# Reordering the ends of a fused vision kernel: weight pieces and constants at the start, tile choice, scatters, adds and combine weights in the last turn

## What was changed

- The last turn's VectorE does picks 27 to 43 (the choice of the 27 last tiles) in one go right behind pick 26; its GpSimd issues scatters 1 to 7 right behind scatter 0, ahead of all its adds.
- The first `fate` of the last tiles no longer waits for the last turn's scaled groups and landed adds.
- Pieces 2 to 6 are loaded right behind the first patches, ahead of the constants; attention's constants, `w_o` among them, go ahead of the loads of pieces 7 to 11. ScalarE splits pieces 7 to 9 ahead of the first embedding's steps. TensorE's wait ahead of attention asks for the low parts of pieces 0 to 3, not of all 12.

```diff
+LAST_BEHIND = {("pick", 26): [("pick", k) for k in PICK_NUMBERS if k > 26],
+               ("scatter", 0): [("scatter", n) for n in range(1, 8)]}
+HURRIED = [step for steps in LAST_BEHIND.values() for step in steps]
...
             def turn(u):
-                for name, *args in order:
-                    p = turn_of((name, *args), u)
-                    if exists(p, name, *args):
+                for step in order:
+                    name, *args = step
+                    p = turn_of(step, u)
+                    if exists(p, name, *args) and not (turn_is(p, LAST) and step in HURRIED):
                         steps[name](p + 1 if name in EMBEDDING else p, *args)
+                    if turn_is(p, LAST):
+                        for hurried, *at in LAST_BEHIND.get(step, ()):
+                            steps[hurried](p, *at)
...
@@ sync, before_attention
-                for i in range(2, ATTN_PIECES + FFN_STAGES):
-                    load_piece(i)
                 const(s_attn_const, gn[:, GN_IN, :], a["gn_wb"])
                 const(s_attn_const, rot_tab[:, :, :], a["c_rot"])
-                for i in range(ATTN_PIECES + FFN_STAGES, 2 * len(PIECES)):
-                    load_piece(i)
                 const(s_attn_const, mask[:, :, :], a["c_mask"])
                 const(s_attn_const, heads64[:, :], a["c_heads"])
                 const(s_attn_const, w_o[:, :, :], a["w_o"])
+                for i in range(ATTN_PIECES + FFN_STAGES, 2 * len(PIECES)):
+                    load_piece(i)
@@ sync, load
                     "a p c t -> (a p) c t")).then_inc(s_patch, 16)
+                if not later(p):
+                    for i in range(2, ATTN_PIECES + FFN_STAGES):
+                        load_piece(i)
@@ scalar
             nc.scalar.activation(ident[:, :], swap[:, 0, 0:P], ACT.Copy).then_inc(s_ident, 1)
+            for i in range(ATTN_PIECES + FFN_STAGES, ATTN_PIECES + 2 * FFN_STAGES):
+                split_piece(i)
             def before_attention():
-                for i in range(ATTN_PIECES + FFN_STAGES, 2 * len(PIECES)):
+                for i in range(ATTN_PIECES + 2 * FFN_STAGES, 2 * len(PIECES)):
                     split_piece(i)
@@ vector, fate
-                    if not turn_is(p, 2):
-                        dve.wait_ge(s_scaled_y, routed(LAST if turn_is(p, FLUSH) else p - 1, GROUPS - 1))
-                        dve.wait_ge(s_add, 16 * tiles_done(LAST if turn_is(p, FLUSH) else p - 1, TILES - 1))
+                    if not turn_is(p, 2) and not turn_is(p, FLUSH):
+                        dve.wait_ge(s_scaled_y, routed(p - 1, GROUPS - 1))
+                        dve.wait_ge(s_add, 16 * tiles_done(p - 1, TILES - 1))
@@ tensor, before_attention
-                pe.wait_ge(s_wlo, 2 * len(PIECES))
+                pe.wait_ge(s_wlo, ATTN_PIECES)
```

## What the kernel has to compute

```python
h = tok(x, W, b, class_token, pos_embed)           # (64, 197, 192), patches of 768 values
h = concatenate([h, txt], axis=1)                  # (64, 229, 192)
h = h + attn(layernorm(h))                         # 6 heads, dqk 128, dv 64, xPos, causal decay mask,
                                                   # group norm over (dv, T), silu gate, Wo
xt = layernorm(h).reshape(-1, 192)
w, idx = gate(xt)                                  # softmax, best 2 of 4 groups, then best 2 of 8 experts
per_expert = einsum(g(xt @ W1 + B1, xt @ W3 + B3), W2) + B2
h = h + routed(per_expert, w, idx) + shared_ffn(xt)
```

## Baseline

| | before |
|---|---|
| median of 3 runs | 2603.39 us |
| profiled execution, time | 2602.28 us |
| profiled execution, span | 2600.5 us |
| PE busy | 2248.6 us (86%) |
| ACT busy | 1588.0 us (61%) |
| DVE busy | 1583.2 us (61%) |
| POOL busy | 1310.1 us (50%) |
| PE busy, 20 to 40 us and 40 to 60 us | 6.13 and 7.79 us of 20 |
| PE busy, 2450 to 2500 us and 2500 to 2550 us | 28.03 and 35.21 us of 50 |
| granted clock in those two late stretches | 0.67 and 0.70 of full speed |

### One profiled run, no edit

The page is one execution under the profiler, slowest core; times in us unless marked ns, Lnnn a source line. Parts: engine busy times, 40 slices in busy tenths (PEclk is TensorE's granted clock), DMA queues, the critical chain, the costliest instruction groups (busy, mean ns, idle before and its releaser), DMA issues. The chain is left out here.

```text
span 2600.5 us, 50823 instructions
## 1 busy us (share of the span) xinstructions
PE 2248.6 (86%) x12886; PEld 1962.9 (75%) x12886; DVE 1583.2 (61%) x4999; ACT 1588.0 (61%) x3904; POOL 1310.1 (50%) x1154
## 2 busy tenths in 40 slices
PE   4789999889999998999899899999999898987564
PEld 3678878778888877888788788778788777876453
DVE  4556667666667667666666666666667667664221
ACT  3446666666666666666666666666666666664232
POOL 1244555655555555665555555665555555654233
PEclk7899999999999999999999999999999999998576
DMA  6301222222212222222212222222212222211222
GB/s 168 83 29 52 56 56 50 51 59 58 56 39 51 54 54 49 52 59 58 56 37 53 55 53 50 53 59 58 56 39 51 54 54 48 53 39 41 58 47 28
DMA packets 161393, 141.44 MB, mean 54 GB/s; under 512 B 20188, under 2 KB 154525, under 8 KB 161342
## 3 DMA queue, kind: packets, MB, share of 16 engines
q1 hardware_dynamic: 113630, 89.85, 12.9%
q0 software_dynamic: 47712, 50.98, 11.3%
HBM read 78.56 MB, written 65.91 MB: 56 GB/s over the span
## 5 line engine op out<-in xcount | busy, mean ns | idle before, releaser
L805 POOL TENSOR_TENSOR swap<-swap,rot_tab 128x458 f32<-128x458 f32 x384 | 452.3, 1223 | 209.5 <-ACT swap L926 202.8
L838 POOL DMA_INDIRECT slots<-x2row,index x254 | 251.9, 992 | 602.6 <-DVE heads L1398 472.5
L849 POOL DMA_INDIRECT out<-hb,tile_id x217 | 358.8, 1653 | 229.7 <-ACT hb L1062 102.8
L1173 DVE TENSOR_TENSOR qk<-psA,rot_tab 128x458 f32<-128x458 f32 x384 | 242.7, 632 | 215.3 <-ACT swap L926 208.5
L1180 DVE TENSOR_TENSOR qk<-qk,swap 128x458 f32<-128x458 f32 x384 | 274.7, 729 | 63.3 <-POOL swap L805 62.0
L925 ACT ACTIVATE swap<-psA 64x458 f32<-64x458 f32 x384 | 211.7, 551 | 127.5 <-DVE qk L1180 104.6
L1536 PE MATMUL psF<-w_tok,patch 128*128 128x192 f32 (+1 forms) x1536 | 258.9, 329 | 4.6 <-DMA patch<-in_patches 4.6
L1536 PEld LDWEIGHTS psF<-w_tok,patch 128*128 128x128 f32 (+1 forms) x1536 | 253.6, 179 | 5.5 <-DMA patch<-in_patches 5.3
L1731 PE MATMUL psF<-w,gT 97*128 (+1 forms) x744 | 182.6, 367 | 84.8 <-ACT gT L1055 51.0
L1041 ACT ACTIVATE hb<-psF 128x384 f32<-128x384 f32 x202 | 94.2, 466 | 230.0 <-PE psF L1524 183.2
L1604 PE MATMUL psA<-qk 128*128 128x229 f32 x768 | 220.5, 369 | 2.6 <-DVE prob L1187 2.6
(11 more groups left out here) (250 smaller groups left out, 5984.6 us busy)
## 6 DMA issues: line engine op xcount, KB each, us to landing
patch<-in_patches SPq DMA_DIRECT2D x32, 1176.0 KB, 6.5
xt<-slots SPq DMA_DIRECT2D x244, 100.5 KB, 2.4
out<-hid SPq DMA_DIRECT2D x64, 96.0 KB
out<-hid SPq DMA_DIRECT2D x64, 75.8 KB
slots<-x2row,index POOLq DMA_INDIRECT x254, 2.5
slots<-in_c_fill SPq DMA_DIRECT2D x36, 100.5 KB, 2.5
out<-hb,tile_id POOLq DMA_INDIRECT x217, 3.6
hid<-in_txt SPq DMA_DIRECT2D x64, 24.0 KB
```

What stands on the lines that cost most here:

```text
L805: nc.gpsimd.tensor_tensor(s, s, rot_tab[:, k:k + 1, :].to_broadcast([P, 2, T]), ALU.mult).then_inc(s_sin, 1)
L838: nc.gpsimd.indirect_dma_start(slots, bass.IndirectOffsetOnAxis(ap=index[:, slot, c:c + 1], axis=0), x2row[:, c, :], None).then_inc(s_scat ...
L849: nc.gpsimd.indirect_dma_start(out_rows, bass.IndirectOffsetOnAxis(ap=tokens_of[:, j:j + 1], axis=0), hb[:, buffer_of(p, g), j % 2, :], No ...
L1173: nc.vector.tensor_tensor(qk[:, n, :].rearrange("p (b t) -> p b t", b=2), psA[:, n % 4, 0:TT].rearrange("p (b t) -> p b t", b=2), rot_tab[ ...
```

## Measured

The edit saved 0.7% of the run time.

| | before | after |
|---|---|---|
| median | 2604.02 us (6 runs) | 2586.53 us (6 runs, 2583.74 to 2588.13) |
| ratio to before | | 0.993, 95% interval 0.9917 to 0.9943 |
| profiled execution, time | 2602.28 us | 2583.74 us |
| profiled execution, span | 2600.5 us | 2581.9 us |
| PE busy, 20 to 40 and 40 to 60 us | 6.13 and 7.79 of 20 | 3.06 and 16.64 of 20 |

The change makes the kernel faster: by the ratio 18 us, with an interval of 15 to 22 us. Busy time is the same on every engine within 4 us; what shrank is waiting.

What follows compares the result with a forecast made beforehand. The prediction took TensorE to bound the turns between, `w_o` the start and a serial chain of 27 adds the end. Its savings added: 2603.4 - 8 - 9 = about 2586.4 us; forecast 2586.5 us, range 2581 to 2594.

Steps and rivals of the forecast that it cites:

- the start was forecast at 8 us: Start of the kernel: of about 12 us TensorE idled for `w_o`, 8 us would be kept.
- the end at 9: Last turn into the last tiles: dropping the wait of `fate` would gain 9 us of a 14.6 us gap.
- the end is set by when the first is issued: Last tiles: 27 serial adds, 113.2 us from first to last, set the end, so their starting time counts.
- the first group would start about 7 us earlier: Last tiles: without the wait of `fate`, VectorE's step of the held-back group starts about 7 us earlier.
- Early choice and late adds cancel: Last turn: choosing tiles early helps the first fetches; scatters ahead of adds delay `hb` by one to two us; these cancel.
- The mechanism forecast for the scatters: Last turn: scatters put ahead of adds delay the release of `hb` by one to two us.
- That `w_o` held the start: Start: TensorE began only at 52.2 us, after 12.5 us idle ended by `w_o`, issued behind all weight pieces' loads.
- The splits were taken for a cost only: Start: ScalarE's three splits ahead of the first normalisation were among the reasons only 8 of 12 us would be kept.
- That pieces 2 to 6 delay the embedding's constants: Start: the embedding's constants queue behind pieces 2 to 6, another reason not all 12 us come back.
- The way to the other side: Rival: early scatters cost 10 us at the end, start gains nothing, `fate` gives 9: about 2604 us; chance of slower 0.02.

## Afterwards

### Why the prediction was right in time, and which of its steps were not

Forecast was 2586.5 us, in 2581 to 2594; measured were 2586.53 us, 17.5 us less than before by the medians and 18 by the ratio. That the total is nearer than its terms is luck: the start was forecast at 8 us and gave 6.7 in the traces, the end at 9 and gave 11.0, with 0.8 more in the adds behind it.

**The main cause: a wait of `fate`.** The last 27 adds are serial, 112 to 113 us from the first to the last in the kernel before and after, about 4.35 us each, and nothing in the change shortens them; so the end is set by when the first is issued. That step was right. `fate`, VectorE's step that reads the combine weights of the last tiles, stood until the last turn's last add had landed, though the adds of the turn read their rows' numbers from `tile_id` and those of the last tiles from `qk`, so nothing the wait guarded was in use; behind it in VectorE's order stood the first group's `prod`. From the last turn's first scatter to the first of the 27 adds the kernel took 57.05 us before and 46.02 after. With only that wait dropped from the kernel before it took 44.79 us and the kernel 2589.53 us (ratio 0.9945); with the wait put back into the changed kernel 57.98 us and 2595.21 us (0.9973).

**The size of the end's term.** Forecast was that the first group would start about 7 us earlier and 9 us be gained in all. From the same scatter, `prod` came 42.1 us before and 34.6 after: 7.5 us. From `prod` to the first add it was 14.9 us and became 11.4: 3.5 us where 2 had been counted. In the kernel before, the first tiles' last products stood behind the transposes of the next four tiles, for which TensorE waited 1.7 us until they were fetched; after, they were there. That is the 11.0.

```profile
2472.51 0.76 PE L1691 MATMUL psF<-ident,xt 128*128 128x128 f32 x2 [1.69 <-DMA xt<-slots]
```

**"Early choice and late adds cancel" came out only in part, and its size is not settled.** With the wait dropped, the early choice of tiles shortened the distance to the first of the 27 adds by 1.8 us (44.79 to 42.95), and the scatters ahead of the adds lengthened it by 3.1 (to 46.02). The mechanism forecast for the scatters, buffers of `hb` released later, is in the trace: the turn's first add left 10.3 us after the first scatter instead of 2.7, and ScalarE's first step on the last tiles' results waited for an add to land, 34.1 us after the scatter instead of 31.4. But counted to the last add, the three kernels took 156.9, 157.2 and 158.4 us, so of the 1.8 nothing and of the 3.1 some 1.1 us remained in these single executions. While the wait stood, the same two reorderings made no difference (57.79 and 57.98 us, 2595.77 and 2595.21 us). The times do not resolve them: 2586.09 us without the early scatters, 2586.53 with.

**The start: one term too large, and one of its costs a help.** The forecast kept 8 of the 12 us that TensorE had waited for `w_o`, and counted ScalarE's three splits ahead of the first normalisation among what eats up the rest. The first projection came 6.0 us earlier (52.21 to 46.19) and VectorE's first rotation, which needs it, 6.05 (55.84 to 49.79); with only the start changed the kernel took 2595.77 us, 6.6 less than before.

That `w_o` held the start was right. In the kernel before, VectorE was through the last weight piece at 51.09 us, idled 1.10 us for `w_o`, and 3.41 us more for the copy of the first projection, which TensorE had begun only when `w_o` landed. Without these two idle times the rotation would have come at about 51.3 us, an estimate from these rows, so `w_o`, together with TensorE's wait for all 12 pieces, which ended at 51.1 us, accounts for some 4.5 of the 6 us. The other 1.5 needed the pieces to come through sooner.

The splits were taken for a cost only. They do hold the first projection back, by 1.9 us (44.3 us without them ahead, 46.2 with), but they bring the rotation forward. All 12 weight pieces must go through staging buffers that ScalarE and VectorE both empty, and VectorE does no rotation until the last is through: a second path, which ended only 1.1 us ahead of `w_o`. With the three splits put back and the rest of the start as changed, the first projection started at 44.3 us, earlier than in the changed kernel (46.2), yet the last piece was through only at 54.3 us and the first rotation came at 54.7. TensorE, whose projections fill four banks of PSUM, stopped after four of them and stood 5.35 us for it. The second turn's first projection came at 124.6 us, against 115.9 in the changed kernel and 122.6 before, and the kernel took 2596.0 us (ratio 0.9965, against 0.9930 for the whole change), some 9 us more. In that kernel the embedding's constants also came late, behind the early pieces 2 to 6, which put the three splits 3.85 us later than in the kernel before; what late splits would cost without that was not tried, nor `w_o` ahead with nothing else changed.

That pieces 2 to 6 delay the embedding's constants was right, but the delay was hidden: with these pieces put back the constants landed 7.5 us earlier and the first rotation moved by 0.3 us, as ScalarE then waited 7.1 us for piece 7. The time was 2581.44 us (ratio 0.9911, 0.9894 to 0.9928, against 0.9917 to 0.9943), so no gain from loading them early is shown, and a cost of a few us is not excluded.

**The way to the other side did not occur.** It was that scatters ahead of the adds would push back the last turn's adds by 10 us while the start gained nothing. The last turn's last add did come later after the first scatter, but by 1.3 us (38.1 to 39.4), and the start gained its 6 to 7 us.

### What to carry to other kernels

When a serial chain sets the end, look for the engine that has been idle longest ahead of its first link, and ask of each wait there whether any buffer it guards is really in use in that last pass. Where an engine waits long for one transfer, look for the path that ends just ahead of it: here `w_o` ended the wait at 52.2 us, but the last weight piece was through only at 51.1, so the saving needed both moved. Follow the first consumer of the results too, since a freed producer stops again at the next full buffer. A reordering is worth measuring apart from the wait it travels with: here the early choice and the early scatters did nothing behind the wait, and without it no gain of theirs is shown.

### What the runs showed of the hardware

Indirect accumulating DMAs of 128 rows of 192 floats to DRAM, each waiting for the one before, repeated every 4.35 us on the mean of the last 27 adds before the change and every 4.32 us after: 1.54 us on GpSimd and mostly some 2.7 us until the next could go (the idle time in the add rows). From issue to landing one of them took 3.5 us in both traces, the median of the 27. The Trainium skill, "DMA: Bandwidth & Descriptors", section "Anatomy of one DMA — SWDGE (gpsimd) path", puts a fixed cost of about 2.0 us on a DMA issued from GpSimd, most of it the wait for the write's receipt. By its formula 98 KB come to an estimated 2.2 us. The 3.5 us measured are 1.3 us above that, and the measurement decides; no run varied the size, so how the 3.5 us divide is not shown.

In the changed kernel GpSimd's power of 4 columns on the way to the first normalisation took 1.84 us, and 1.04 us in the kernel before. These are its rows in the timeline of the changed kernel:

```profile
35.95 1.06 DVE L1101 SCALAR_TENSOR_TENSOR wZ<-qk,wB_hi 64x866 fp32r<-64x866 f32 x1
36.08 1.84 POOL L805 TENSOR_TENSOR rstd<-rstd,neg_half 128x4 f32<-128x4 f32 x1 [34.47 <-DVE rstd L1163]
```

and this is its row in the kernel before:

```profile
32.41 1.04 POOL L797 TENSOR_TENSOR rstd<-rstd,neg_half 128x4 f32<-128x4 f32 x1 [30.80 <-DVE rstd L1153]
```

VectorE's operation of two SBUF inputs had started 0.13 us earlier and ended at 37.01; the rest, 0.91 us, is near the step's own 1.04. The Trainium skill, "SBUF — State Buffer", section "Who interferes with whom", says that a VectorE instruction with two SBUF inputs contends with a GpSimd instruction that reads SBUF, for a pair of ports that only one of them holds at a time, and that the order of issue decides which one blocks; the rows agree, with 0.8 us lost. It cost nothing here, as ScalarE was busy with the splits until 39.49 us.
